# Latent attention: which engine adds the last pair's rotated queries, and the orders of four engines

### What is the reference?

```python
# hidden_q: layernorm of x; kv_c: the context; H=16 heads, K=128, D_CQ=192, D_C=64, R=64
q_hk = (hidden_q @ Wq.T).reshape(Bv, Sv, H, K)
q_big = jnp.einsum('bshk,hkq->bshq', q_hk, w_kc_q)
q_big = _apply_rope(q_big, sin_q[None, :, None, :], cos_q[None, :, None, :])   # x * cos + rotate_half(x) * sin
kv_r = _apply_rope(kv_c, sin_k[None], cos_k[None])
q_r = jnp.einsum('bshq,hqr->bhsr', q_big, W_qr)
k_r = jnp.einsum('bld,hdr->bhlr', kv_r, W_kr)
scores = jnp.einsum('bhsr,bhlr->bhsl', q_r, k_r)
attn = jax.nn.softmax(scores, axis=-1)
ctx_c = jnp.einsum('bhsl,bld->bhsd', attn, kv_r)
ctx_lat = jnp.einsum('bhsd,hkd->bhsk', ctx_c, w_kc_kv)
ctx = ctx_lat.transpose(0, 2, 1, 3).reshape(Bv, Sv, H * K)
return ctx @ Wo.T
```

### Which lines change?

GpSimd now adds the two parts of all eight pairs; VectorE's own add for the last pair and its semaphore `last_roped` are gone. The four lists are written anew: on GpSimd the low parts of the expert weights come earlier (`low` 0 and 1 ahead of pair 2's add) and pair 7's add stands behind `low` 6, on TensorE work of other pairs is put between, on ScalarE the splits come earlier.

```diff
--- before.py
+++ after.py
@@ -146,33 +146,33 @@
 
 
 
-PE_LATENT = (("heads", 0), ("heads", 1), ("spread", 0), ("heads", 2), ("queries", 0), ("queries", 1), ("rest_queries", 0),
-             ("rest_queries", 1), ("fold", 13), ("heads", 3), ("fold", 14), ("queries", 2), ("rest_queries", 2),
-             ("reduced", 0), ("rest_reduced", 0), ("heads", 4), ("queries", 3), ("rest_reduced", 1), ("scores", 0),
-             ("rest_queries", 3), ("reduced", 1), ("queries", 4), ("heads", 5), ("reduced", 2), ("scores", 1),
-             ("rest_queries", 4), ("rest_reduced", 2), ("heads", 6), ("reduced", 3), ("fold", 15), ("scores", 2),
-             ("rest_reduced", 3), ("turned", 0), ("queries", 5), ("rest_queries", 5), ("values", 0), ("reduced", 4),
-             ("scores", 3), ("rest_reduced", 4), ("turned", 1), ("queries", 6), ("rest_queries", 6), ("heads", 7),
-             ("scores", 4), ("rest_reduced", 5), ("turned", 2), ("queries", 7), ("rest_queries", 7), ("reduced", 5),
-             ("values", 1), ("scores", 5), ("output", 0), ("output", 1), ("turned", 3), ("rest_reduced", 6), ("reduced", 6),
-             ("reduced", 7), ("values", 2), ("scores", 6), ("rest_reduced", 7), ("turned", 4), ("scores", 7), ("values", 3),
-             ("turned", 5), ("output", 2), ("values", 4), ("output", 3), ("turned", 6), ("output", 4), ("values", 5),
-             ("turned", 7), ("output", 5), ("values", 6), ("values", 7), ("output", 6), ("output", 7))
-ACT_LATENT = (("heads", 0), ("heads", 1), ("heads", 2), ("fold", 13), ("heads", 3), ("fold", 14), ("reduced", 0),
-              ("heads", 4), ("reduced", 1), ("scores", 0), ("split", 0), ("heads", 5), ("split", 1), ("split", 2),
-              ("reduced", 2), ("scores", 1), ("heads", 6), ("split", 3), ("fold", 15), ("split", 4), ("reduced", 3),
-              ("scores", 2), ("split", 5), ("values", 0), ("split", 6), ("split", 7), ("reduced", 4), ("scores", 3),
-              ("split", 8), ("split", 9), ("heads", 7), ("scores", 4), ("reduced", 5), ("values", 1), ("scores", 5),
-              ("reduced", 6), ("values", 2), ("reduced", 7), ("scores", 6), ("values", 3), ("scores", 7), ("values", 4),
-              ("values", 5), ("values", 6), ("values", 7))
-POOL_LATENT = (("queries", 0), ("queries", 1), ("queries", 2), ("queries", 3), ("scaled", 0), ("low", 0), ("queries", 4),
-               ("scaled", 1), ("low", 1), ("low", 2), ("scaled", 2), ("queries", 5), ("low", 3), ("scaled", 3),
-               ("queries", 6), ("scaled", 4), ("low", 4), ("low", 5), ("scaled", 5), ("low", 6), ("scaled", 6), ("low", 7),
-               ("scaled", 7), ("low", 8), ("low", 9))
+PE_LATENT = (("heads", 0), ("heads", 1), ("spread", 0), ("queries", 0), ("queries", 1), ("rest_queries", 0),
+             ("rest_queries", 1), ("heads", 2), ("fold", 13), ("fold", 14), ("heads", 3), ("rest_reduced", 0),
+             ("queries", 2), ("queries", 3), ("reduced", 0), ("rest_queries", 2), ("rest_queries", 3), ("scores", 0),
+             ("rest_reduced", 1), ("heads", 4), ("reduced", 1), ("fold", 15), ("queries", 4), ("heads", 5),
+             ("rest_reduced", 2), ("scores", 1), ("reduced", 2), ("rest_queries", 4), ("heads", 6), ("rest_reduced", 3),
+             ("reduced", 3), ("scores", 2), ("turned", 0), ("queries", 5), ("rest_queries", 5), ("values", 0),
+             ("reduced", 4), ("scores", 3), ("turned", 1), ("rest_reduced", 4), ("queries", 6), ("rest_queries", 6),
+             ("heads", 7), ("scores", 4), ("turned", 2), ("queries", 7), ("rest_reduced", 5), ("rest_queries", 7),
+             ("reduced", 5), ("values", 1), ("scores", 5), ("reduced", 6), ("values", 2), ("rest_reduced", 6), ("output", 0),
+             ("turned", 3), ("output", 1), ("rest_reduced", 7), ("scores", 6), ("reduced", 7), ("turned", 4), ("values", 3),
+             ("scores", 7), ("values", 4), ("turned", 5), ("output", 2), ("output", 3), ("turned", 6), ("output", 4),
+             ("values", 5), ("turned", 7), ("output", 5), ("values", 6), ("values", 7), ("output", 6), ("output", 7))
+ACT_LATENT = (("heads", 0), ("heads", 1), ("heads", 2), ("fold", 13), ("fold", 14), ("heads", 3), ("split", 0), ("split", 1),
+              ("reduced", 0), ("heads", 4), ("scores", 0), ("reduced", 1), ("fold", 15), ("split", 2), ("split", 3),
+              ("heads", 5), ("reduced", 2), ("scores", 1), ("heads", 6), ("reduced", 3), ("split", 4), ("split", 5),
+              ("scores", 2), ("values", 0), ("split", 6), ("split", 7), ("reduced", 4), ("scores", 3), ("split", 8),
+              ("heads", 7), ("split", 9), ("scores", 4), ("reduced", 5), ("values", 1), ("reduced", 6), ("scores", 5),
+              ("values", 2), ("reduced", 7), ("scores", 6), ("values", 3), ("scores", 7), ("values", 4), ("values", 5),
+              ("values", 6), ("values", 7))
+POOL_LATENT = (("queries", 0), ("queries", 1), ("low", 0), ("low", 1), ("queries", 2), ("queries", 3), ("scaled", 0),
+               ("low", 2), ("low", 3), ("queries", 4), ("scaled", 1), ("low", 4), ("queries", 5), ("scaled", 2), ("low", 5),
+               ("queries", 6), ("scaled", 3), ("scaled", 4), ("low", 6), ("queries", 7), ("scaled", 5), ("low", 7),
+               ("low", 8), ("scaled", 6), ("low", 9), ("scaled", 7))
 DVE_LATENT = (("queries", 0), ("queries", 1), ("queries", 2), ("scores", 0), ("queries", 3), ("sums", 0), ("scores", 1),
               ("queries", 4), ("sums", 1), ("scores", 2), ("turned", 0), ("queries", 5), ("sums", 2), ("scores", 3),
               ("turned", 1), ("queries", 6), ("sums", 3), ("scores", 4), ("turned", 2), ("sums", 4), ("queries", 7),
-              ("scores", 5), ("turned", 3), ("sums", 5), ("scores", 6), ("turned", 4), ("scores", 7), ("sums", 6),
+              ("scores", 5), ("turned", 3), ("sums", 5), ("scores", 6), ("turned", 4), ("sums", 6), ("scores", 7),
               ("turned", 5), ("sums", 7), ("turned", 6), ("turned", 7))
 
 FIRST_REDUCED = {p: min(("rest_reduced", "reduced"), key=lambda stage: PE_LATENT.index((stage, p))) for p in range(HP)}
@@ -460,8 +460,8 @@
         folded, fold_act, fold_dve = sem("folded"), sem("fold_act"), sem("fold_dve")
         c_var, xc_ready, hT_ready, hT_dve, hT_act, spread_ready, deviations, tables_ready = (
             sem(n) for n in ("c_var", "xc_ready", "hT_ready", "hT_dve", "hT_act", "spread_ready", "deviations", "tables_ready"))
-        heads_ready, heads_sb, lq_ready, lq_turned, roped, last_roped, qr_ready, q_pair_sb = (
-            sem(n) for n in ("heads_ready", "heads_sb", "lq_ready", "lq_turned", "roped", "last_roped", "qr_ready", "q_pair_sb"))
+        heads_ready, heads_sb, lq_ready, lq_turned, roped, qr_ready, q_pair_sb = (
+            sem(n) for n in ("heads_ready", "heads_sb", "lq_ready", "lq_turned", "roped", "qr_ready", "q_pair_sb"))
         ls_ready, lneg_ready, lexp_done, linv_ready, lscaled, lpT_ready, lpT_sb, lpv_done = (
             sem(n) for n in ("ls_ready", "lneg_ready", "lexp_done", "linv_ready", "lscaled", "lpT_ready", "lpT_sb", "lpv_done"))
         ctxT_sb, lout_done = sem("ctxT_sb"), sem("lout_done")
@@ -635,10 +635,8 @@
 
 
             def add_turned(p):
-                if p < HP - 1:
-                    g.wait_ge(lq_turned, p + 1)
-                    nc.gpsimd.tensor_tensor(own_cos[p % 2][:], own_cos[p % 2][:], partner_sin[p % 2][:], ALU.add
-                                            ).then_inc(roped, 1)
+                g.wait_ge(lq_turned, p + 1)
+                nc.gpsimd.tensor_tensor(own_cos[p % 2][:], own_cos[p % 2][:], partner_sin[p % 2][:], ALU.add).then_inc(roped, 1)
 
             def scale_probs(p):
                 g.wait_ge(linv_ready, p + 1)
@@ -1159,10 +1157,7 @@
 
             def reduced_may_begin(p, stage):
                 if stage == FIRST_REDUCED[p]:
-                    if p < HP - 1:
-                        pe.wait_ge(roped, p + 1)
-                    else:
-                        pe.wait_ge(last_roped, 1)
+                    pe.wait_ge(roped, p + 1)
                     copy_done(len(FOLD_KINDS) * p)
                     if p == 0:
                         copied_out(6)
@@ -1512,10 +1507,6 @@
                 low, high = slice(0, P // 2), slice(P // 2, P)
                 nc.vector.tensor_tensor(partner[high], src[low], sinq[low], ALU.mult)
                 nc.vector.tensor_tensor(partner[low], src[high], sinq[high], ALU.mult).then_inc(lq_turned, 1)
-                if p == HP - 1:
-
-                    dve.wait_ge(lq_turned, HP)
-                    nc.vector.tensor_tensor(mine[:], mine[:], partner[:], ALU.add).then_inc(last_roped, 1)
 
             def maxima_c(p):
                 dve.wait_ge(ls_ready, p + 1)
```

### What does the profiler show before the change?

How to read it: one execution, slowest core, us unless ns; L and a number is a source line. 1 busy time by engine, 2 the same in 40 slices (tenths; PEclk the granted TensorE clock), 3 DMA queues, 4 the chain that set the end, 5 groups by cost and what they waited for, 6 DMA issues and landing times.

```text
span 128.5 us, 2606 instructions; the slowest of 8 cores (125.5 to 128.5 us)
## 1 busy us (share of the span) xinstructions
PE 116.9 (91%) x880; PEld 84.7 (66%) x880; DVE 86.5 (67%) x203; ACT 76.8 (60%) x191; POOL 53.9 (42%) x96
## 2 busy tenths in 40 slices
PE   5959898999789999999946999899999999999991
PEld 2335476655669776777733677478688888888880
DVE  0957977769753977889894534366398788688421
ACT  4436999897951418997404340366496877776330
POOL 5570999969130353999993389030000000000000
PEclk9999999999999999999997579999999999999999
DMA  4899999999999999999999997200000000000001
GB/s 116 171 313 291 317 351 309 305 335 321 317 343 321 324 332 314 319 328 335 316 335 350 338 329 272 90 0 3 5 3 0 0 0 5 0 0 0 0 0 41
DMA packets 6492, 25.21 MB, mean 196 GB/s; under 512 B 720, under 2 KB 1616, under 8 KB 6224
## 3 DMA queue, kind: packets, MB, share of 16 engines
q1 hardware_dynamic: 6192, 24.89, 59.9%
q10 hardware_dynamic: 288, 0.16, 0.5%
HBM read 24.92 MB, written 0.13 MB: 195 GB/s over the span
## 4 chain that ended last, share of the span: by engine, by line
PE 72%; DVE 15%; DMA 3%; ACT 2%; issue 2%; POOL 2%; SPq 0%; DVEq 0%; POOLq 0%; ACTq 0%
PE pair_bank L1284 18%; PE pair_bank L1309 11%; PE pair_bank L1132 5%; PE pair_bank L1202 3%; DMA qin<-queries_in 3%; PE pair_bank L1009 3%; PE pair_bank L1298 3%; PE pair_bank L1214 3%; PE pair_bank L902 3%; PE pair_bank L1229 3%; PE pair_bank L1238 2%; DVE own_cos L1518 2%; PE pair_bank L893 2%; PE pair_bank L1149 2%; PE pair_bank L982 2%
## 5 line engine op out<-in xcount | busy, mean ns | idle before, releaser
L1576 DVE TENSOR_TENSOR act_u<-silu,pair_bank 128x256 f32<-128x256 f32 x16 | 6.7, 421 | 9.0 <-ACT silu L861 8.2
L861 ACT ACTIVATE silu<-pair_bank,rstd 128x256 f32<-128x256 f32 (+1 forms) x17 | 7.8, 463 | 6.9 <-PE pair_bank L1284 6.8
L800 ACT ACTIVATE probs_all<-pair_bank,lneg 128x256 f32<-128x256 f32 x16 | 7.5, 473 | 6.3 <-DVE lneg L1522 6.3
L640 POOL TENSOR_TENSOR own_cos<-own_cos,partner_sin 128x384 f32<-128x384 f32 x7 | 7.0, 1004 | 9.5 <-DVE partner_sin L1514 9.5
L647 POOL TENSOR_SCALAR probs_all<-probs_all,linv 128x256 f32<-128x256 f32 x16 | 7.5, 482 | 5.0 <-DVE linv L1528 5.0
L1132 PE MATMUL pair_bank<-hT,query_raw 128*128 128x128 f32 x64 | 8.6, 279 | 0.6 <-ACT hT L789 0.6
L871 ACT COPY actT<-pair_bank 128x256 f32<-128x256 f32 x16 | 6.0, 373 | 4.6 <-PE pair_bank L1298 3.6
L1534 DVE COPY probsT_all<-pair_bank 128x512 f32<-128x512 f32 x8 | 5.5, 689 | 4.7 <-PE pair_bank L1214 4.7
L953 PE MATMUL pair_bank<-filler 128*128 128x512 bf16 x25 | 7.4, 444 | 1.3 <-POOL filler L525 1.3
L1132 PEld LDWEIGHTS pair_bank<-hT,query_raw 128*128 128x128 f32 x64 | 7.7, 192 | 1.4 <-issue 1.4
L427 POOL TENSOR_TENSOR own_low<-own_quads,w_high 128x256 fp32r<-128x256 f32 x12 | 8.4, 729 | 0.0
(11 more groups left out here) (248 smaller groups left out, 330.3 us busy)
## 6 DMA issues: line engine op xcount, KB each, us to landing
fold_raw<-experts SPq DMA_DIRECT2D x6, 768.0 KB, 23.9
fold_raw<-fold_w SPq DMA_DIRECT2D x8, 512.0 KB, 16.7
query_raw<-query_w SPq DMA_DIRECT2D x8, 448.0 KB, 19.6
own_quads<-experts SPq DMA_DIRECT2D x4, 768.0 KB, 20.7
query_raw<-experts SPq DMA_DIRECT2D x4, 768.0 KB, 24.4
w_raw<-w SPq DMA_DIRECT2D x2, 1024.0 KB, 11.6
w_raw<-experts SPq DMA_DIRECT2D x2, 768.0 KB, 23.1
par<-params SPq DMA_DIRECT2D x1, 640.0 KB, 16.6
```

Of the source, the lines that this page charges most:

```text
L640: nc.gpsimd.tensor_tensor(own_cos[p % 2][:], own_cos[p % 2][:], partner_sin[p % 2][:], ALU.add).then_inc(roped, 1)
L800: last = nc.scalar.activation(probs[p % 4][:, j], pair_bank[scores_pair(p)][:, j, 0:T], ACT.Exp, bias=lneg[:, h:h + 1], accum_out=lsum[:, ...
L861: nc.scalar.activation(silu[n % 2][:, 0:w], bank[n % 4][:, 0:w], ACT.Silu, scale=rstd[:]).then_inc(silu_done, 1)
```

### How long did it take before?

| | before |
|---|---|
| median of 3 runs | 130.26 us (130.18 to 130.31) |
| profiled execution | 130.31 us, its longest span 128.5 us |
| spans of cores 0 to 7 | 128.5, 126.2, 127.4, 128.1, 128.5, 126.5, 127.8, 125.5 us |
| mean granted TensorE clock of cores 0 to 7 | 0.973, 0.999, 0.987, 0.973, 0.973, 0.987, 0.973, 0.999 |
| busy share of core 0 | PE 91%, DVE 67%, ACT 60%, POOL 42% |
| chain that ended last | PE 72%, DVE 15%, DMA 3%, ACT 2% |
| scaling of probabilities, POOL L647 | 16 instructions, mean 482 ns |
| latent stage, core 0 | about 38 to 82 us |

### What did the forecast say?

TensorE was taken to set the time, losing it to waits behind VectorE's last-pair add and the slow clock after. Half of each, 1.5 and 1.7 us, gave 130.3 - 3.2 = 127.1 us, range 125.0 to 129.6 us.

### What happened to the run time?

Run time went down by 3.7%.

| | before | after |
|---|---|---|
| median | 130.28 us (130.18 to 130.60, 4 runs) | 125.48 us (125.44 to 125.84, 4 runs) |
| ratio to before, 95% interval | | 0.9633 [0.9609, 0.9658] |
| spans of cores 0 to 7 | in the table of before | 122.5, 123.2, 123.5, 123.4, 123.0, 123.2, 123.7, 122.9 us |
| mean granted clock of the cores | 0.973 to 0.999 | 1.0 on all eight |
| first product of `heads`, end of `output` 7 | 37.24, 82.00 us (core 0) | 37.41, 77.24 us (core 6) |

The 4.8 us are all in the latent stage: on the slowest core of either profile it begins at nearly the same time (0.17 us later after the change) and ends 4.76 us sooner. Ratios are taken from fast runs alone, without those in which the cores of one die showed a lower clock and took longer, so they can differ a little from the quotient of the medians.

What follows compares the result with a forecast made beforehand.

Steps and rivals of the forecast that it cites:

- That GpSimd held the add up: Latent stage, last pair: four low-part subtractions on GpSimd, 2.78 us from 64.38, probably hold up VectorE's 3.03 us add.
- When the last add would end: GpSimd's new list: last pair's add ends at 69.7 us at worst, 67 to 68 us expected.
- The 6.2 us of work put ahead of it: GpSimd's new list: one add, one pair of scalings, three more low-part halves than before pair 6's add ended, 63.5 us.
- That the gain would lie in TensorE's new order and in VectorE's freedom from the add: Latent stage: gain from PE's order and 3.03 us off VectorE, not from an earlier last pair.
- The two terms of the sum: TensorE around the last pair's add: 1.5 us from waits and 1.7 us from slow clock, 3.2 us off 130.3.
- The slow clock: TensorE behind the waits, clock 0.61 and 0.63 for 9 us: cost at most 3.4 us, half counted, 1.7 us.
- The waits: TensorE waits 1.81 us for the last add and 1.05 us for the query copy; half of 2.9 counted, 1.5 us.
- The way to slower: Low parts ahead of pair 2's add hold it; PE stalls early and late, low clock twice: about 131.5 us; slower 0.11.

### Why was the prediction right in direction and range, and low in its sum?

The forecast was 127.1 us, within 125.0 to 129.6 us; the kernel takes 125.48 us, from 130.28, which is 0.5 us inside the lower end of the range. It held that VectorE's add of the last pair, held up by GpSimd's work, was what cost time, and counted half of TensorE's waits and half of the slow clock behind them.

**The main cause.** In the kernel before, VectorE's 128x384 add for the last pair took 3.03 us because GpSimd ran four subtractions for the low parts of expert weights at the same time, and everything behind it waited: the last pair's product for 1.81 us, and, through the maximum and the exponentials of pair 5, the scores of pair 6 for 1.05 us; then the clock fell on six of eight cores in the profiled execution. With the add alone moved to GpSimd, and all orders as before, the kernel took 125.30 us (0.9639 of before, [0.9618, 0.9661]), the same as with the whole change. With the add left on VectorE but GpSimd's list rearranged so that it stood idle at that time and the last scalings came early, the add took 0.56 us and the kernel 125.55 us. So the cause is the overlap of the add with GpSimd's work and what stood behind it, not which engine adds; on GpSimd the add itself takes 1.00 us, longer than 0.56.

**That GpSimd held the add up** was put as probable in the forecast, and is shown. With four GpSimd instructions beside it the add took 3.03 us and ended 0.41 us behind the last of them (67.57 against 64.38 + 2.78); with two, 1.67 us and 0.42 us behind; with none, 0.56 us. The Trainium skill's page "SBUF — State Buffer", section "Who interferes with whom", says that a Vector instruction with two SBUF inputs contends with a GpSimd instruction that reads SBUF. The same page of the Trainium skill, section "Summary: rules for kernel authors", says that the second of the two to issue is fully blocked until the first finishes. The trace agrees that the add, which came second and has both inputs in SBUF, was held up. It does not agree on how long: each of GpSimd's instructions took 0.7 us, and the add ended only behind the last of the four.

**When the last add would end** was worked out from GpSimd's list as 69.7 us at worst and 67 to 68 us as likely; it ended at 67.05 us. The 6.2 us of work put ahead of it were in part taken up by idle time: between pair 0's add and 55 us GpSimd stood idle for 0.72 + 1.20 + 1.94 = 3.9 us before, and 0.72 + 1.42 = 2.1 us after. Pair 0's add also began 0.7 us sooner (42.88 against 43.55 us).

**That the gain would lie in TensorE's new order and in VectorE's freedom from the add** was right in its second half only. What counts is that VectorE is free in time: the maximum of pair 5 starts at 64.80 instead of 67.61 us. With the old lists and the add on GpSimd ahead of the low parts it ended at 65.83 us, nothing had to be put in between, and the time was the same. So TensorE's new order is not needed for the gain; that it is needed once the new GpSimd list puts the last add late is likely, but was not run by itself. The new orders with the add left on VectorE took 126.97 us: one half of low parts instead of two beside the add, 1.67 us for it, and 1.38 us of TensorE waiting.

**The two terms of the sum** were each cut to half, and each came to about three quarters; this is the step that made the sum low. The slow clock was counted at 1.7 us, of 3.4 at most; with filler matmuls in the two waits and nothing else changed, the clock stayed at 1.00 and the kernel took 127.55 us, 2.5 us less (1.9 to 2.9). The waits were counted at 1.5 us, of 2.9, with no reason given for the half; from the kernel with fillers to the one with the add alone moved it is 127.55 - 125.30 = 2.25 us more, and of the 1.81 + 1.05 us of waits one of 0.61 us was left there, in another place. Together 4.8 us, not 3.2. Two reasons were given for halving the clock's part. One, that the work behind the waits is bound by chains between engines, did not show: with the clock at 1.00 in the kernel with fillers TensorE waited for no other engine from 50 us to the end of the stage. The other, that a shorter gap may still lower the clock on some core, did not come true for the change: with 0.61 us of waiting all eight cores kept 1.0. It does come true at longer waits: 1.38 us (the new orders with the add on VectorE) left core 1 at 0.986, and 1.90 us (GpSimd idle beside the add, but its last scalings late) left cores 0 and 7 at 0.986.

**The way to slower** was that low parts ahead of pair 2's add hold it up and TensorE stalls, for about 131.5 us, a time that was named without a sum. These low parts did run ahead of it, and cost nothing. That add began at 48.31 us instead of 47.47, and TensorE, with other work in its order, waited for nothing between 40 and 66 us.

### What carries over to other kernels?

An elementwise instruction that takes several times what its shape explains (3.03 us here, where the same shape takes 1.00 us on the slower engine) should be set beside what GpSimd does at that time; here, moving it to the other engine and moving GpSimd's work in its order gave the same gain. Count also the short work behind the slow instruction that others wait for, and the TensorE clock: here the waits were worth 2.25 us and the clock they let fall another 2.5. When GpSimd's work is pushed back to make room, look for what else stands behind it: a list that left the last scalings behind four halves of low parts took 128.19 us, one that put them ahead of all but one half 125.55 us.

### What did the runs show of the hardware that was not expected?

- The add, with both inputs in SBUF, was not let in between two GpSimd instructions that follow each other without idle time: it waited for all four, 2.6 us, not only for the 0.7 us of the one that ran when it began. With two such instructions beside it, it ended 0.42 us behind the second. On the evidence of this case, the hold-up of this add is as long as GpSimd's unbroken row of such instructions.
- VectorE's multiplications with one input in PSUM and one in SBUF did not feel GpSimd: all sixteen for `partner_sin` take 0.55 to 0.56 us, also between 55 and 64 us, where GpSimd is busy 9.00 of 9 us. The Trainium skill, "SBUF — State Buffer", section "Who interferes with whom", says that a Vector instruction with at most one SBUF input, outside its two-port modes, does not contend; the trace agrees.
- A `tensor_scalar` from SBUF to SBUF (`xn`, 128x256) did feel it: beside GpSimd's low parts, in the kernel with the add on VectorE and the last scalings early, it took 0.67 to 0.69 us on all eight cores, against 0.35 us in the kernel before. But it ended at 77.79 us (core 7), while GpSimd's row went on to 79.05 us. So this one did not wait for the whole row; why it differs from the add is open.
- The clock does not follow from the length of the waits alone. Core 1 of the kernel before waited 1.79 and 1.06 us at the same place as core 0 with 1.81 and 1.05, and kept 1.00 in every stretch read, while core 0 ran from 70 to 74 us at 0.50, that is 1.2 GHz. With the new orders and the add on VectorE all eight cores waited 1.4 us, and one lost clock in the profiled execution; with the wait of 1.9 us on all eight, two did there, and three to five in the other executions. What decides between the cores is open. Busy times and clock (the last number but two) of the kernel before, first core 0, then core 1 in two stretches:

```profile
70.00:74.00 4.00, 4.00 (x20) 2.37 (x20) 1.82 (x3) 1.19 (x5) 1.95 (x4) 0.50 0.99 342
...
68.00:72.00 4.00, 2.73 (x26) 1.92 (x26) 2.56 (x6) 1.99 (x9) 1.76 (x4) 1.00 1.00 358
72.00:77.00 5.00, 5.00 (x46) 3.44 (x43) 2.65 (x6) 2.37 (x11) 4.30 (x8) 1.00 0.99 328
```
